# Gate rows spread over the partitions by DMA from device memory, in place of selector matmuls

## The chip, the cores and the metric

The kernel runs on one core of a Trainium2 chip. Time is the device time of one execution in microseconds (us); the number reported is the median of several executions. Engines: PE (TensorE, matmuls), DVE (VectorE), ACT (ScalarE), POOL (GpSimd) and SP (SyncE, which here only issues DMAs). They run at once, each through its own instructions in order, and wait for each other by semaphores.

## The reference

Two layers act on x of 16 x 128 tokens with 128 features. Each layer is an attention with 16 heads and then a mixture of experts. What matters here are the gates, one weight for each token and expert:

```python
# layer 0: 8 experts, two of them chosen per token
w  = softmax(masked, axis=1)
eh = silu(einsum('td,edh->teh', t, ew1) + eb1[None])
eo = einsum('teh,ehd->ted', eh, ew2) + eb2[None]
y  = t + einsum('te,ted->td', w, eo)
# layer 1: 16 experts, q, k, v and the output are each a mixture
y = einsum('nc,ech->neh', x, p)          # p is q_proj, k_proj or v_proj
q = einsum('ne,neh->nh', w, y)           # k, v likewise
z = einsum('ne,nh->enh', w, o)           # o: attention over q, k, v
out = einsum('enh,ehc->nc', z, o_proj)
```

## The kernel before

The program is seven blocks, each closed by a barrier over all engines: the first loads, then for each layer an attention, a routing block (`route`) and an experts block (`experts0`, `experts1`). Everything stays in SBUF. Tokens are treated in G = 4 groups of GW = 512 columns, features along the partitions.

**Routing.** DVE computes the gates as [token, expert] (`ex`). L797 divides by the row sum; L799 and L800 split the result in two parts of the fp32r type, high and rest, side by side in `wpad`. PE turns `wpad` with the identity (L861), and ACT and DVE copy the turned rows to `wT` (L826, L803): expert e is partition e, its rest partition E + e. L746 builds the selectors `sel0` and `sel1`, a matrix of zeros and ones for each expert.

**Spreading a gate row.** To weight 128 features of 512 tokens, the one row of gates has to stand on all 128 partitions. A matmul of the expert's selector with `wT` does this and adds high and rest (L975 in layer 0, L1140 in layer 1). The result lies in a bank of PSUM, two banks in turn (`WB`), and DVE reads it from there.

**experts0.** For each group, 16 halves v (8 experts, HC = 2 halves each). PE: three matmuls for the hidden half (the helper `three`, L875 to L877), with a selector matmul before the first half of each expert. ACT: silu into `hs` (L950). DVE: `hw = hs * WB` (L929). ACT: high part `zh` (L940). POOL: rest `zl = hw - zh` (L902). PE: three matmuls down into `Y`, four halves later. `hw` has two buffers, so product v waits for the rest of v - 2; `zh` and `zl` have four. Once per group a bias matmul opens `Y` (L965).

**experts1.** For each group a loop of 16 experts for q, k and v (below: the qkv loop): DVE weights the input (L1062), ACT takes the high part (L1113), POOL the rest (L1027), PE runs nine matmuls and the selector matmul of a later expert. The attention of the group before is threaded into it by the numbers of `ATTEND_PE` and its like. Then a loop of 16 experts for the output (the output loop): DVE weights the attention's result `oT` into two buffers `hs` (L1081), PE multiplies by `proj_o` in plain fp32 (L1231, two records in the trace each) and runs the selector matmul for two experts on. It waits for product e before both. SP only sends each finished group out (L1019). The order of each engine is written out by hand.

Of the kernel before, what the change touches and what calls it, by code (L numbers as in the profile page):

```python
# [6 lines left out]
ALU = mybir.AluOpType  # L7
# [12 lines left out]
G, GT = 4, 4  # L20
GW = GT * S
# [67 lines left out]
def setup(nc, k, a):  # L89
# [9 lines left out]
    k.sel0 = sb("sel0", [128, E0, 128], F32R)  # L99
    k.sel1 = sb("sel1", [128, E1, 128], F32R)  # L100
# [6 lines left out]
    for n in range(2):  # L107
# [34 lines left out]
              (k.eb2[0:E0, :], a["eb2"]), (k.eb2[E0:2 * E0, :], a["eb2"]),  # L142
# [73 lines left out]
def ffn_room(k, n):  # L216
# [12 lines left out]
    k.wT, k.wpad = sb("wT", [128, B * S], F32R), sb("wpad", [128, B, 128], F32R)  # L229
# [439 lines left out]
def route(nc, k, n):  # L669
# [19 lines left out]
    with nc.Block() as block:  # L689
        @block.gpsimd  # L690
# [29 lines left out]
        def _(dve):  # L720
# [21 lines left out]
            dve.memset(r2(k.wpad[:]), 0.0).then_inc(pad_r, 1)  # L742

            rows = lambda first: k.ident[:, first:first + E].unsqueeze(2).broadcast_to([128, E, 128])
            SEL = k.sel1 if n else k.sel0
            dve.tensor_tensor(SEL[:], rows(0), rows(E), ALU.add).then_inc(sel_r, 1)  # L746
# [82 lines left out]
        def _(pe):  # L829
# [29 lines left out]
            for g in range(G):  # L859
                for t in range(GT):  # L860
                    mm = pe.matmul(TR[g][:, t * S:t * S + S], k.wpad[:, g * GT + t, :], k.identr[:],  # L861
                                   start=True, stop=True)
                mm.then_inc(turned, 1)
# [16 lines left out]
def experts0(nc, k):  # L880
# [6 lines left out]
    WB, U, Y, T = k.bank[0:2], k.bank[2:4], k.bank[4], k.bank[5]  # L887
    wb_r, u_r, silu_r, hw_r, high_r, low_r, down_r, y_r, yc_r, yt_r, res_r = map(sem, (
        "wB", "up", "silu", "weighted", "high", "low", "down", "y", "y_copied", "yT", "residual"))
# [9 lines left out]
    with nc.Block() as block:  # L899
        def low(eng, v):  # L900

            eng.tensor_tensor(k.zl[v % Z][:], k.hw[v % 2][:], r2(k.zh[v % Z][:]), ALU.subtract).then_inc(low_r, 1)  # L902

# [9 lines left out]
        def _(dve):  # L913
            def body(g):
                for v in range(N):
# [9 lines left out]
                    if c == 0:  # L925
                        after(dve, wb_r, g * E0 + e + 1)
# [29 lines left out]
        def _(pe):  # L956
            def body(g):
                first, end = isinstance(g, int) and g == 0, isinstance(g, int) and g == G

                def down(v, u):  # L960
                    e, c = v // HC, v % HC
                    if v == 0:
                        if not first:
                            stand(pe, yc_r, g)
                        pe.matmul(Y[:], k.eb2[0:2 * E0, :], r2(k.wT[0:2 * E0, bass.ds(g * GW, GW)]), start=True, stop=False)  # L965
# [32 lines left out]
def experts1(nc, k, a):  # L998
# [7 lines left out]
    QKV, WB, A, M, O = k.bank[0:3], k.bank[3:5], k.bank[5], k.bank[6], k.bank[7]  # L1006
    (wb_r, z_r, high_r, low_r, used_r, qkvc_r, qkv_r, owb_r, oz_r, oused_r, s_r, max_r, nms_r, exp_r, sum_r, p_r,
     pt_r, ptc_r, vn_r, vnc_r, o_r, oc_r, oT_r, oTc_r, out_r, put_r, sent_r) = map(sem, (
        "qkv_wB", "qkv_z", "qkv_high", "qkv_low", "qkv_used", "qkv_copied", "qkv", "o_wB", "o_z", "o_used", "scores",
        "max", "neg_max", "exp", "sum", "probs", "probsT", "probsT_copied", "v_turned", "v_copied", "o", "o_copied",  # L1010
        "outT", "outT_copied", "out", "out_put", "sent"))
    N, Z = E1, 4

# [283 lines left out]
```

## Time and profile before

| | us |
|---|---|
| median of 3 runs (801.64 to 805.95) | 805.72 |
| span of the profiled execution | 802.2 |
| experts0 in it, 214.9 to 324 | 109.1 |
| experts1 in it, 545.3 to the end | 256.9 |

The span goes from the first to the last instruction of one execution. It stands within the range of the runs and 3.5 below their median. Busy time of PE is modelled and counts overlapping matmuls as busy, so the cadence of a loop, from one instruction to the same one an expert later, says more than a busy share. The median adds at most a few us around the span.

### The profile page before, as it was taken

What the parts mean: (1) busy time and instruction counts of PE and PEld (TensorE: products, weight loads), DVE (VectorE), ACT (ScalarE), POOL (GpSimd) and SP (SyncE); (2) the same over time, 40 slices, a digit from 0 to 9 for tenths busy, and PEclk for the clock granted to TensorE, in tenths of its full rate; (3) what the DMA queues carried; (4) which work ended last, traced back from release to release, by engine and by line L of the source; (5) the groups of instructions that cost most, each with busy time, mean ns of one, the idle gap of its engine ahead of it and who ended that gap; (6) DMA issues with size and microseconds to landing.
All of it is one profiled execution on the core that took longest, in us unless ns stands there. A gap on an engine that the chain in (4) does not pass through costs nothing. (4 is left out here: it accounts for less than half of the span.)

```text
span 802.2 us, 12672 instructions
## 1 busy us (share of the span) xinstructions
PE 648.3 (81%) x3619; PEld 464.2 (58%) x3634; DVE 407.5 (51%) x916; ACT 340.8 (42%) x669; POOL 370.0 (46%) x555
## 2 busy tenths in 40 slices
PE   1688899845499999478898885518989999999997
PEld 1456666523377777256665653416868658658742
DVE  2455677547544444467767663573223343343364
ACT  1256676643387787145556654202223113113210
POOL 2356565435287787545544440743545135125200
PEclk9899999976599999659979897556999999999999
DMA  2462335400000000022222220000000000000000
GB/s 83 104 194 71 74 75 141 145 16 0 1 0 2 0 0 0 23 53 67 60 61 66 63 73 14 0 0 1 1 1 1 0 14 1 0 14 1 0 14 13
DMA packets 46595, 29.00 MB, mean 36 GB/s; under 512 B 6208, under 2 KB 45136, under 8 KB 45648
## 3 DMA queue, kind: packets, MB, share of 16 engines
q1 hardware_dynamic: 46544, 28.39, 13.2%
q8 instruction: 24, 0.39, 0.2%
q14 instruction: 27, 0.22, 0.1%
HBM read 10.54 MB, written 1.05 MB: 14 GB/s over the span
## 5 line engine op out<-in xcount | busy, mean ns | idle before, releaser
L1027 POOL TENSOR_TENSOR z_low<-hw,z_high 128x512 fp32r<-128x512 f32 x64 | 81.9, 1284 | 139.5 <-ACT z_high L1113 139.5
L902 POOL TENSOR_TENSOR z_low<-hw,z_high 128x512 fp32r<-128x512 f32 x64 | 82.7, 1293 | 34.8 <-ACT z_high L940 32.9
L1113 ACT ACTIVATE z_high<-hw 128x512 fp32r<-128x512 f32 x64 | 40.2, 632 | 134.5 <-DVE hw L1062 134.4
L1062 DVE TENSOR_TENSOR hw<-tT,bank 128x512 f32<-128x512 f32 x64 | 43.6, 686 | 93.0 <-PE bank L1140 83.9
L440 DVE TENSOR_REDUCE negm<-bank 128x4 f32<-128x512 f32 x128 | 82.3, 683 | 16.8 <-PE bank L512 15.9
L385 ACT ACTIVATE pt<-bank 128x512 f32<-128x512 f32 x128 | 69.8, 595 | 35.4 <-PE bank L519 35.2
L875 PE MATMUL bank<-z_high,proj_high 128*128 128x512 f32 x192 | 77.7, 404 | 5.8 <-POOL z_low L1027 5.8
L876 PE MATMUL bank<-z_high,proj_low 128*128 128x512 f32 x192 | 77.4, 403 | 0.0
L877 PE MATMUL bank<-z_low,proj_high 128*128 128x512 f32 x192 | 77.0, 401 | 0.0
L929 DVE TENSOR_TENSOR hw<-hs,bank 128x512 f32<-128x512 f32 x64 | 44.0, 688 | 60.3 <-POOL z_low L902 47.7
L519 PE MATMUL bank<-q2exp,kd 128*128 128x512 f32 x128 | 56.2, 493 | 18.6 <-ACT pt L385 10.4
L512 PE MATMUL bank<-kexp,q 128*128 128x512 f32 x128 | 65.3, 564 | 4.6 <-DMA kexp<-kd 3.3
L1140 PE MATMUL bank<-wT,sel 128*128 128x512 f32 x128 | 60.7, 478 | 6.5 <-PEq L66 1.8
L1231 PE MATMUL bank<-hs,proj_o 128*128 128x512 f32 x128 | 65.1, 593 | 0.0
L1081 DVE TENSOR_TENSOR hs<-oT,bank 128x512 f32<-128x512 f32 x64 | 43.9, 687 | 41.3 <-PE bank L1231 31.6
L950 ACT ACTIVATE hs<-bank,eb 128x512 f32<-128x512 f32 x64 | 44.0, 688 | 24.4 <-PE bank L877 24.1
L370 POOL TENSOR_SCALAR_AFFINE_SELECT pt<-pt 128x512 f32<-128x512 f32 x64 | 38.6, 636 | 29.8 <-ACT pt L385 29.7
L519 PEld LDWEIGHTS bank<-q2exp,kd 128*128 128x128 f32 x128 | 24.8, 202 | 45.0 <-ACT pt L385 32.4
L1140 PEld LDWEIGHTS bank<-wT,sel 128*128 128x128 f32 x128 | 24.2, 191 | 43.4 <-DVE hs L1081 28.4
L875 PEld LDWEIGHTS bank<-z_high,proj_high 128*128 128x128 f32 x192 | 37.0, 193 | 16.2 <-ACT z_high L1113 7.9
L528 PE MATMUL bank<-wkv,ctxc 128*128 128x256 f32 x64 | 26.2, 498 | 22.9 <-DMA ctxc<-in_ctxT 22.9
L598 PE MATMUL bank<-identr,qpad 128*128 128x128 f32 x256 | 40.3, 305 | 4.9 <-DVE qpad L480 2.8
(197 smaller groups left out, 1368.0 us busy)
## 6 DMA issues: line engine op xcount, KB each, us to landing
kexp<-kd SPq DMA_DIRECT2D x128, 64.0 KB, 2.1
q2exp<-q SPq DMA_DIRECT2D x128, 64.0 KB, 2.1
proj<-in_proj SPq DMA_DIRECT2D x3, 1024.0 KB, 5.1
ctxc<-in_ctxT SPq DMA_DIRECT2D x32, 64.0 KB, 2.1
ew<-in_ew SPq DMA_DIRECT2D x2, 1024.0 KB
x_res<-in_x SPq DMA_DIRECT2D x1, 1024.0 KB, 4.9
proj_o<-in_proj SPq DMA_DIRECT2D x1, 1024.0 KB, 5.2
out_y<-x_res SPq DMA_DIRECT2D x4, 256.0 KB, 2.5
```

The source lines that it names most:

```text
L385: act.activation(k.pt[q][:], ST[q % 2][:], ACT.Exp, scale=SCALE).then_inc(exp_r, 1)
L440: dve.tensor_reduce(k.negm[:, par, PER * q:PER * q + PER], SC[q % 2][:].rearrange("p (h s) -> p h s", s=S), AX.X, ALU.max, negate=True).th ...
L512: pe.matmul(SC[q % 2][:], k.q1[par][:, q, :], k.kexp[par][:, q, :, :], start=n == 1, stop=True, skip_group_check=n == 0).then_inc(s_r, 1)
L519: pe.matmul(ST[q % 2][:], k.kd[(m - 1) % KD][:, q, :], k.q2exp[pp][:, q, :, :], start=True, stop=True).then_inc(st_r, 1)
L875: pe.matmul(out, wh, xh, start=first, stop=False)
L876: pe.matmul(out, wl, xh, start=False, stop=False)
L877: return pe.matmul(out, wh, xl, start=False, stop=last)
L902: eng.tensor_tensor(k.zl[v % Z][:], k.hw[v % 2][:], r2(k.zh[v % Z][:]), ALU.subtract).then_inc(low_r, 1)
L929: dve.tensor_tensor(k.hw[c][:], k.hs[c][:], WB[e % 2][:], ALU.mult).then_inc(hw_r, 1)
L1027: pool.tensor_tensor(k.zl[e % Z][:], k.hw[e % 2][:], r2(k.zh[e % Z][:]), ALU.subtract).then_inc(low_r, 1)
L1140: pe.matmul(bank[:], k.sel1[:, e, :], k.wT[:, bass.ds(g * GW, GW)], start=True, stop=True).then_inc(done, 1)
L1231: pe.matmul(O[:], k.p1[3][:, e, :], k.hs[e % 2][:], start=e == 0, stop=e == N - 1).then_inc(oused_r, 1)
```

## The change

The gates are no longer split. One instruction writes them to `wpad` in plain fp32, PE transposes them, and after the last copy to `wT` SP stores the rows of each group in device memory (`wrows`), four DMAs, and waits for all of them before the routing block ends. In the experts blocks SP fetches each row with a DMA that reads it 128 times, once for each partition, 256 KB, into one of RING = 8 buffers `wb` in SBUF. In experts0 a buffer belongs to an expert, and group g's row is fetched when group g - 1 has used its own. In experts1 the 128 uses (64 in the qkv loops, 64 in the output loops) take the buffers in turn, and a fetch waits until the use eight places earlier has been weighted. The selectors, their matmuls and the two PSUM banks are gone. DVE takes both inputs of its product from SBUF.

```diff
+    k.wrows = [nc.dram_tensor(f"wrows{n}", (G, (E0, E1)[n], GW), F32).ap() for n in range(2)]
...
+    k.wT, k.wpad = sb("wT", [128, B * S]), sb("wpad", [128, B, 128])
+    k.wb = [sb(f"wb{m}", [128, GW]) for m in range(RING)]
...
+        @block.sync
+        def _(sp):
+            sp.wait_ge(out_r, G)
+            for g in range(G):
+                sp.dma_start(k.wrows[n][g], k.wT[0:E, g * GW:(g + 1) * GW]).then_inc(rows_r, 16)
+            sp.wait_ge(rows_r, 16 * G)
...
-            dve.tensor_tensor(SEL[:], rows(0), rows(E), ALU.add).then_inc(sel_r, 1)
...
-            link(dve.tensor_tensor(ex, ex, wide(k.rn[:, 1, :]), ALU.mult))
             dve.wait_ge(pad_r, 1)
-            link(dve.tensor_copy(k.wpad[:, :, 0:E], ex))
-            dve.tensor_tensor(k.wpad[:, :, E:2 * E], ex, r2(k.wpad[:, :, 0:E]), ALU.subtract).then_inc(wpad_r, 1)
+            dve.tensor_tensor(k.wpad[:, :, 0:E], ex, wide(k.rn[:, 1, :]), ALU.mult).then_inc(wpad_r, 1)
...
+            for g in range(G):
+                for e in range(E0):
+                    if g:
+                        sp.wait_ge(hw_r, HC * ((g - 1) * E0 + e + 1))
+                    sp.dma_start(k.wb[e][:], k.wrows[0][g, e].partition_broadcast(128)).then_inc(wb_r[e], 16)
...
-                    dve.tensor_tensor(k.hw[c][:], k.hs[c][:], WB[e % 2][:], ALU.mult).then_inc(hw_r, 1)
+                    dve.tensor_tensor(k.hw[c][:], k.hs[c][:], k.wb[e][:], ALU.mult).then_inc(hw_r, 1)
...
-                            pe.matmul(WB[e % 2][:], k.sel0[:, e, :], k.wT[:, bass.ds(g * GW, GW)], start=True,
-                                      stop=True).then_inc(wb_r, 1)
...
+            def broadcast(g, e, use):
+                sp.dma_start(k.wb[use % RING][:], k.wrows[1][g, e].partition_broadcast(128)).then_inc(wb_r[use % RING], 16)
+            for use, (g, o, e) in enumerate(ORDER):
+                if use >= RING:
+                    og, oo, oe = ORDER[use - RING]
+                    sp.wait_ge(oz_r if oo else z_r, og * N + oe + 1)
+                broadcast(g, e, use)
...
-                        dve.tensor_tensor(k.hw[e % 2][:], src, WB[e % 2][:], ALU.mult).then_inc(z_r, 1)
+                        dve.tensor_tensor(k.hw[e % 2][:], src, k.wb[use % RING][:], ALU.mult).then_inc(z_r, 1)
...
-                    dve.tensor_tensor(k.hs[e % 2][:], k.oT[:], WB[e % 2][:], ALU.mult).then_inc(oz_r, 1)
+                    dve.tensor_tensor(k.hs[e % 2][:], k.oT[:], k.wb[use % RING][:], ALU.mult).then_inc(oz_r, 1)
...
-                        if e + 2 < N:
-                            qkv_weights(g, e + 2)
-                        elif g != 0:
-                            o_weights(e + 2 - N)
```

Line numbers of the changed kernel differ by a few (L929 becomes L939, L875 becomes L876, L1231 becomes L1223). DVE at the seam from the routing block of layer 0 to experts0, before: the split of the gates, then products that read a PSUM bank (`bank`).

```order
L796 RECIPROCAL rn<-rn 128x16
L797 TENSOR_TENSOR ex<-ex,rn 128x16x8
L799 CAST wpad<-ex 128x16x8
L800 TENSOR_TENSOR wpad<-ex,wpad 128x16x8
L803 CAST wT<-bank 128x512 x2
L929 TENSOR_TENSOR hw_3<-hs_3,bank 128x512 x16
```

The same place now, where `wb` is the ring in SBUF.

```order
L800 RECIPROCAL rn<-rn 128x16
L802 TENSOR_TENSOR wpad<-ex,rn 128x16x8
L805 COPY wT<-bank 128x512 x2
L690 UNCONDITIONAL_BRANCH
L922 UNCONDITIONAL_BRANCH
L939 TENSOR_TENSOR hw_3<-hs_3,wb_3 128x512 x16
```

Two small instructions have left the seam, and the product has two inputs in SBUF where it had one. PE in experts1, from one expert of the qkv loop to the next, before (`z_high`, `z_low` are `zh`, `zl`; `proj_high`, `proj_low` the weights' two parts).

```order
L877 MATMUL bank2<-z_low0_6,proj_high2_6 128x512
L1140 MATMUL bank4<-wT_6,sel1 128x512
L875 MATMUL bank0<-z_high1_6,proj_high0_6 128x512
L876 MATMUL bank0<-z_high1_6,proj_low0_6 128x512
L877 MATMUL bank0<-z_low1_6,proj_high0_6 128x512
L875 MATMUL bank1<-z_high1_6,proj_high1_6 128x512
L876 MATMUL bank1<-z_high1_6,proj_low1_6 128x512
L877 MATMUL bank1<-z_low1_6,proj_high1_6 128x512
L875 MATMUL bank2<-z_high1_6,proj_high2_6 128x512
L876 MATMUL bank2<-z_high1_6,proj_low2_6 128x512
L877 MATMUL bank2<-z_low1_6,proj_high2_6 128x512
L1140 MATMUL bank3<-wT_6,sel1 128x512
```

PE now, at the end of the first such loop that is followed by an output loop.

```order
L876 MATMUL bank2<-z_high3_6,proj_high2_6 128x512
L877 MATMUL bank2<-z_high3_6,proj_low2_6 128x512
L878 MATMUL bank2<-z_low3_6,proj_high2_6 128x512
L1223 MATMUL bank7<-hs0_6,proj_o 128x512
L1223 MATMUL bank7<-hs1_6,proj_o 128x512
```

Nine matmuls per expert stand where ten did, and one in the output loop where two did. SP, which had nothing between the loads and the four stores of the result, now has these rows in the two layers.

```order
L695 DMA wrows<-wT 8x512 x4
L912 DMA wb_3<-wrows 128x512 x32
...
L695 DMA wrows<-wT 16x512 x4
L690 UNCONDITIONAL_BRANCH
L1024 UNCONDITIONAL_BRANCH
L1031 DMA wb_6<-wrows 128x512 x64
L1028 DMA out_y<-x_res 128x512
```

The four stores of the rows stand ahead of the first fetch, with the barrier between them, and each stands on the way from the gates to the first product.

## Rows read from the trace of the kernel before

**Rows 1.** Busy us (instructions) by engine in experts0, second attention, experts1; PEclk, DMA
```profile
214.90:324.00 109.10, 107.00 (x439) 81.68 (x440) 45.81 (x67) 80.65 (x133) 82.72 (x64) 0.98 0.00 0
324.00:497.50 173.50, 136.23 (x1028) 97.89 (x1026) 110.46 (x308) 88.91 (x193) 77.51 (x203) 0.83 0.22 55
545.30:802.00 256.70, 241.02 (x944) 167.16 (x944) 98.37 (x152) 58.68 (x120) 81.95 (x64) 0.97 0.01 5
```

**Rows 2.** Costliest groups: busy us, mean ns, then idle before; the selector matmul
```profile
L1140 PE MATMUL bank<-wT,sel 128*128 128x512 f32 x128 | 60.7, 478 | 6.5 <-PEq L66 1.8
```

**Rows 3.** Timeline (start us, duration us, idle before in brackets), qkv loop of experts1
```profile
562.80 0.39 PE L1140 MATMUL bank<-wT,sel 128*128 128x512 f32 x1
563.23 0.69 DVE L1062 TENSOR_TENSOR hw<-tT,bank 128x512 f32<-128x512 f32 x1 [1.63 <-PE bank L1140]
563.95 0.63 ACT L1113 ACTIVATE z_high<-hw 128x512 fp32r<-128x512 f32 x1 [1.69 <-DVE hw L1062]
564.66 1.29 POOL L1027 TENSOR_TENSOR z_low<-hw,z_high 128x512 fp32r<-128x512 f32 x1 [1.03 <-ACT z_high L1113]
565.12 0.39 PE L1140 MATMUL bank<-wT,sel 128*128 128x512 f32 x1
```

**Rows 4.** Timeline, experts0: the selector matmuls of two experts in a row
```profile
224.78 0.39 PE L975 MATMUL bank<-wT,sel 128*128 128x512 f32 x1
227.80 0.39 PE L975 MATMUL bank<-wT,sel 128*128 128x512 f32 x1
```

**Rows 5.** Timeline, second routing block: DVE beside POOL's long instructions
```profile
523.25 0.42 DVE L763 TENSOR_TENSOR logits<-bank,rn 128x256 f32<-128x256 f32 x1 [10.13 <-PE bank L837]
523.71 1.54 DVE L764 TENSOR_TENSOR logits<-logits,sig 128x256 f32<-128x256 f32 x1
525.73 4.14 DVE L778 TENSOR_TENSOR tmp<-logits,top 128x256 f32<-128x256 f32 x1
...
524.91 4.68 POOL L713 TENSOR_TENSOR proj_low<-proj,proj_high 128x2048 fp32r<-128x2048 f32 x1
```

**Rows 6.** Timeline, from the last copy to `wT` over the barrier into experts1
```profile
543.57 0.69 DVE L803 CAST wT<-bank 128x512 fp32r<-128x512 f32 x1 [1.01 <-PE bank L861]
545.34 1.19 PE L1140 MATMUL bank<-wT,sel 128*128 128x512 f32 x2 [1.80 <-PEq L66]
546.14 1.29 DVE L1062 TENSOR_TENSOR hw<-tT,bank 128x512 f32<-128x512 f32 x2 [1.87 <-PE bank L1140]
...
547.57 2.49 POOL L1027 TENSOR_TENSOR z_low<-hw,z_high 128x512 fp32r<-128x512 f32 x2 [17.97 <-ACT z_high L1113]
```

**Rows 7.** DMA issues on SP (start, duration), then KB each and us to landing
```profile
4.68 0.43 SPq L160 DMA_DIRECT2D wo<-in_woT  x1
5.15 0.43 SPq L160 DMA_DIRECT2D bo<-in_bo  x1
...
wo<-in_woT SPq DMA_DIRECT2D x1, 64.0 KB, 2.7
bo<-in_bo SPq DMA_DIRECT2D x1, 64.0 KB, 3.5
out_y<-x_res SPq DMA_DIRECT2D x4, 256.0 KB, 2.5
```

**Rows 8.** Timeline, second routing block: POOL's wait for DVE, and the gates' end
```profile
512.83 2.90 POOL L709 TENSOR_TENSOR sim_nrm<-sim_nrm,mhalf 128x16 f32<-128x16 f32 x1 [1.64 <-DVE sim_nrm L755]
...
538.59 0.42 DVE L797 TENSOR_TENSOR ex<-ex,rn 128x256 f32<-128x256 f32 x1
...
539.85 3.49 PEld L861 LDWEIGHTS bank<-identr,wpad 128*128 128x128 f32 x16 [16.81 <-DVE wpad L800]
```

**Rows 9.** Timeline, output loop of experts1: two experts apart in the steady loop, and its last experts
```profile
634.57 1.02 PE L1231 MATMUL bank<-hs,proj_o 128*128 128x512 f32 x2
...
636.78 1.02 PE L1231 MATMUL bank<-hs,proj_o 128*128 128x512 f32 x2
...
793.16 3.00 PE L1231 MATMUL bank<-hs,proj_o 128*128 128x512 f32 x6
```

More of the change, by code:

```diff
@@ L20 @@
 G, GT = 4, 4
+RING = 8
 GW = GT * S
@@ L741, in _ @@
             norm(G - 1)
-            dve.memset(r2(k.wpad[:]), 0.0).then_inc(pad_r, 1)
-            rows = lambda first: k.ident[:, first:first + E].unsqueeze(2).broadcast_to([128, E, 128])
-            SEL = k.sel1 if n else k.sel0
-            dve.tensor_tensor(SEL[:], rows(0), rows(E), ALU.add).then_inc(sel_r, 1)
+            dve.memset(k.wpad[:], 0.0).then_inc(pad_r, 1)
             if n == 0:
@@ L860, in _ @@
                 for t in range(GT):
-                    mm = pe.matmul(TR[g][:, t * S:t * S + S], k.wpad[:, g * GT + t, :], k.identr[:],
-                                   start=True, stop=True)
+                    mm = pe.transpose(TR[g][:, t * S:t * S + S], k.wpad[:, g * GT + t, :], k.ident[:])
                 mm.then_inc(turned, 1)
@@ L886, in experts0 @@
     sem = lambda s: k.sem(f"X0_{s}")
-    WB, U, Y, T = k.bank[0:2], k.bank[2:4], k.bank[4], k.bank[5]
-    wb_r, u_r, silu_r, hw_r, high_r, low_r, down_r, y_r, yc_r, yt_r, res_r = map(sem, (
-        "wB", "up", "silu", "weighted", "high", "low", "down", "y", "y_copied", "yT", "residual"))
+    U, Y, T = k.bank[2:4], k.bank[4], k.bank[5]
+    wb_r = [sem(f"wB{m}") for m in range(RING)]
+    u_r, silu_r, hw_r, high_r, low_r, down_r, y_r, yc_r, yt_r, res_r = map(sem, (
+        "up", "silu", "weighted", "high", "low", "down", "y", "y_copied", "yT", "residual"))
     N = E0 * HC
@@ L964, in down @@
                             stand(pe, yc_r, g)
-                        pe.matmul(Y[:], k.eb2[0:2 * E0, :], r2(k.wT[0:2 * E0, bass.ds(g * GW, GW)]), start=True, stop=False)
+                        pe.matmul(Y[:], k.eb2[0:E0, :], k.wT[0:E0, bass.ds(g * GW, GW)], start=True, stop=False)
                     pe.wait_ge(low_r, u + 1)
@@ L1005, in experts1 @@
     sem = lambda s: k.sem(f"X1_{s}")
[L1006 to L1007 removed]
+    QKV, A, M, O = k.bank[0:3], k.bank[5], k.bank[6], k.bank[7]
+    wb_r = [sem(f"wB{m}") for m in range(RING)]
+    (z_r, high_r, low_r, used_r, qkvc_r, qkv_r, oz_r, oused_r, s_r, max_r, nms_r, exp_r, sum_r, p_r,
      pt_r, ptc_r, vn_r, vnc_r, o_r, oc_r, oT_r, oTc_r, out_r, put_r, sent_r) = map(sem, (
[L1009 removed]
+        "qkv_z", "qkv_high", "qkv_low", "qkv_used", "qkv_copied", "qkv", "o_z", "o_used", "scores",
         "max", "neg_max", "exp", "sum", "probs", "probsT", "probsT_copied", "v_turned", "v_copied", "o", "o_copied",
@@ L1012, in experts1 @@
     N, Z = E1, 4
+    ORDER = [(g - o, o, e) for g in range(G + 1) for o in range(2) if 0 <= g - o < G for e in range(N)]
+    place = {what: use for use, what in enumerate(ORDER)}
     with nc.Block() as block:
@@ L1016, in _, with send @@
         def _(sp):
-            with sp.Fori(0, G) as g:
-                stand(sp, put_r, g + 1)
-                sp.dma_start(a["out"][:, bass.ds(g * GT, GT), :], k.x[:, bass.ds(g * GT, GT), :]).then_inc(sent_r, 16)
+            def send(g):
+                sp.wait_ge(put_r, g + 1)
+                sp.dma_start(a["out"][:, g * GT:(g + 1) * GT, :], k.x[:, g * GT:(g + 1) * GT, :]).then_inc(sent_r, 16)
+            def broadcast(g, e, use):
[5 more added lines that the diff above has]
+                broadcast(g, e, use)
+                if o == 0 and e == N - 1 and g >= 2:
+                    send(g - 2)
+            send(G - 2)
+            send(G - 1)
             sp.wait_ge(sent_r, 16 * G)
@@ L1137, in _ @@
             tile = lambda x, t: x[:, t * S:t * S + S]
-            def weights(bank, e, g, done):
-                pe.matmul(bank[:], k.sel1[:, e, :], k.wT[:, bass.ds(g * GW, GW)], start=True, stop=True).then_inc(done, 1)
-            def qkv_weights(g, e):
-                if e >= 2 or g < 2:
-                    after(pe, z_r, g * N + e - 1)
-                weights(WB[e % 2], e, g, wb_r)
             def attend(g, stage):
```

39 lines of the change are left out of this document (10 added, 29 removed).

## The prediction

> **What bounds the kernel now.** I read the busy time by stage first [rows 1]. In experts0 and experts1 PE is busy for 107.0 of 109.1 us and 241.0 of 256.7, at a granted clock of 0.98 and 0.97, so a matmul taken from PE there looks like time gained. DMA is idle in both. The costliest groups say how much: the selector matmuls of experts1 alone count 60.7 us of busy time [rows 2]. That is not their price, since neighbouring matmuls overlap. The cadence gives it. In the qkv loop an expert takes 565.12 - 562.80 = 2.32 us for ten matmuls, 0.232 each [rows 3]. In experts0 an expert takes 227.80 - 224.78 = 3.02 us for thirteen, 0.232 each again [rows 4]. PE is full in both loops. The qkv timeline also shows the chain that feeds PE: DVE 0.69, ACT 0.63, POOL 1.29, each starting 0.03 to 0.08 after the one before ends [rows 3]. In the output loop two experts take 636.78 - 634.57 = 2.21 us, 1.10 each [rows 9].
>
> The second reading decides this case. Look at DVE in the routing block while POOL runs its long subtractions [rows 5]. L763 reads one input from PSUM and one from SBUF and takes 0.42 us. L764, of the same size but with both inputs in SBUF, takes 1.54, and L778 takes 4.14. L764 ends at 525.25; if its own work is 0.42, it began at 524.83, just as POOL went to its next instruction at 524.91. L778 ends at 529.87, and POOL at 529.59. So a DVE product with both inputs in SBUF waits for the end of POOL's running instruction when that one reads SBUF too, and then needs what it needs alone; it ends 0.28 us after POOL, for 256 columns. A product with one input in PSUM does not wait. The change turns every gate product (64 in experts0, 64 in each kind of loop of experts1) from the second kind into the first, beside POOL's 1.29 us subtractions.
>
> **Storing the rows.** SP issues four stores after the last copy to `wT`. Issues follow each other by 5.15 - 4.68 = 0.47 us, and a store to device memory lands 2.5 us after its issue [rows 7]: 3 x 0.47 + 2.5 = 3.9 us, all of it ahead of the barrier, where nothing else is left to run. The stores here are smaller (32 KB and less against 256), which may take some tenths off; the longest landing in the rows, 3.5, makes it 4.9. Twice: **+7.8** (7 to 10).
>
> **Routing.** L746 in the second routing block held up POOL, which waited 1.64 us for L755 behind it, and the matmuls wait for POOL [rows 8]: -1.6. From L797 to PE's start there are 539.85 - 538.59 = 1.26 us for three instructions [rows 8]; one remains, some 0.47: -0.8, and about -0.6 in layer 0, where the rows are half as long. In layer 0 L746 lies beside ACT and PE. The transposes in plain fp32 in place of fp32r I take at nothing: they have the same size and number, and either sign of some tenths. Together **-3.0**.
>
> **The first fetch.** In experts1 the first product starts at 546.14, 0.8 after the barrier, behind a selector matmul [rows 6]. Now it waits for a fetch. The nearest row is `bo`, also one row read for all 128 partitions: 3.5 us [rows 7]; from 545.3 this gives 548.8, +2.7. In experts0 the first product also stands behind PE's first three matmuls and a silu, which hide most of it; between 0 and 2.7 I take 0.6. Together **+3.3** (1 with 2.5 us a landing).
>
> **experts0.** Without the selector PE wants 12 x 0.232 = 2.79 us per expert in place of 3.02. But each expert has two products and two subtractions, and product v + 2 waits for subtraction v. When that ends, POOL's next subtraction is ready and starts at once (two in 2.49 us, so 1.25 each [rows 6]), while the product still has a semaphore to pass. It then stands behind 1.25 us of POOL. From POOL's end: 0.28 + 0.27 (256 more columns: 0.69 in [rows 3] less 0.42 in [rows 5]) = 0.55 to the product's end; 0.03 and ACT's 0.63; 0.08 and two subtractions, 2.49. That is 3.78 us per expert, 0.76 above 3.02, and 32 x 0.76 = **+24**. What is late next is everything behind POOL: PE gets its operands late and idles for a quarter. Bounds: if the two engines only alternate without a gap, 2 x (1.25 + 0.53) = 3.56, +17; if ACT's silu (about as long as its high part) gets in ahead once per expert, about 4.1, +34.
>
> The Trainium skill, SBUF — State Buffer, section "Who interferes with whom", says that a VectorE instruction with two SBUF inputs contends with a GpSimd instruction that reads SBUF, and that the one that comes second is blocked for the whole of the other. By that reading product and subtraction never overlap at all, as an estimate 2 x (0.69 + 1.29) = 3.96 us and +30 where the rows give 3.78 and +24; [rows 5] agree with the block and show that DVE's start-up is hidden behind it.
>
> **qkv loops.** PE wants 9 x 0.232 = 2.09 us, 0.23 less, for 64 experts: -14.8. POOL and DVE need 3.78 / 2 = 1.89 of it (2.05 at the upper bound), so PE stays the later, by 0.2 or by almost nothing. The threaded attention adds DVE and ACT work to the chain, for which I give back 1.8: **-13** (-15 to -5).
>
> **Output loops.** POOL is mostly idle there, so the port costs nothing. The selector goes, but the product waits for the matmul two before. At the end of the kernel three experts run without a selector: six records in 3.00 us [rows 9], of which the last matmul's two take the usual 1.02, so (3.00 - 1.02) / 2 = 0.99 per expert in place of 1.10: 60 x 0.11 = 6.6, less a little at the seams: **-6** (-15 if PE gained the whole 0.23, 0 if nothing).
>
> **Fetching.** 32 and 128 fetches of 256 KB. `bo` is issued 0.47 after `wo` and lands 1.27 after it (5.15 + 3.5 against 4.68 + 2.7 [rows 7]), so one such fetch of 128 rows occupies the queue for some 1.3 us, if the number of rows counts and not their length, which is four times that of `bo`. Against 3.8 us per expert in experts0, 2.1 in the qkv loops and 1.0 in the output loops, with eight loaded ahead, 1.3 is hidden: zero. If bytes count, it is 5.1.
>
> The Trainium skill, SBUF — State Buffer, section "Summary: rules for kernel authors", gives 358 GB/s between device memory and SBUF, as an estimate 0.7 us per fetch, which would be hidden by more; no row shows a fetch of this size from one row.
>
> **Sum:** 7.8 - 3.0 + 3.3 + 24 - 13 - 6 = +13.1. On the profiled span of 802.2 this is 815; the median of the runs is 3.5 higher, and there the sum gives 805.7 + 13.1 = 818.8. Lowest ends: 7 - 3 + 1 + 17 - 15 - 15 = -8, 798. Highest: 10 - 3 + 3.3 + 34 - 5 - 0 = +39, 845.
>
> **Rivals.**
> The *faster* side: the products do not wait for POOL. For it speaks that a subtraction here takes 1.29 us and not 4.5, so that a product could find gaps. Then experts0 is set by PE's 2.79 or the chain, which in experts1 starts its third product 548.9 - 546.1 = 2.8 after its first (POOL's first subtraction ends there [rows 6]): -0.22 x 32 = -7, and the sum is 7.8 - 3.0 + 3.3 - 7 - 13 - 6 = -18: 788. Against it stand both long waits of [rows 5]. It decides when a product waits under 0.1 us on average. Halfway, with some 12 us paid in experts0, the kernel comes out even, 805.
>
> *Much slower*: the fetches are the bound. experts1 would take about 240 us, and 128 fetches fill this from 1.9 us each. At 2.5 us it takes 320, and the kernel some 900; at 5.1 more than 1,200. For it speaks the late landing of `bo`, against it that `bo` is the last of ten loads and could have been held up by the others.
>
> *That the clock falls.* In the second attention PE is busy for 136.2 of 173.5 us, a share of 0.79, and the granted clock is 0.83 of full, so at the lower of its levels (1.2 in place of 2.4 GHz) for a third of the time [rows 1]. PE in experts0 would be busy for a like share. Since POOL then sets the pace, a slower PE costs little until an expert needs over 3.8 us; a third at 5.6 us would add up to 0.6 per expert, 19 at most. I keep it inside the range and give it no case.
>
> **Chances.** Port waits as reckoned, 819: 0.60. Even, 805: 0.12. Faster, 788: 0.14. Fetch-bound, 830 upward: 0.14. I tell faster from slower at 0.5%, 4 us, about what a measurement of this kernel can tell: below 801.7 or above 809.8. Faster takes its case and the low edge of the first, 0.18; same 0.14; slower 0.68. For 8 in 10 the range runs from 796 to 846; outside lie the faster case and most of the fetch-bound one.
>
> **What would show it.** In experts0 the product's mean should rise from 0.69 to above 1.2 us, with the wait inside its duration, the cadence of an expert should be near 3.8, and PE's busy share fall. In the qkv loops the cadence should be near 2.1 and in the output loops near 1.0. SP should issue four stores 0.47 apart and the barrier come 3.9 later than now. If products stay at 0.69, the port is the step that failed. If DVE waits for DMA in experts1 after its first product, the fetches are. If PE's matmuls in experts0 stand some 0.46 apart, twice 0.232, it is the clock.

## The result, and the profile after

The changed kernel takes 827.1 us (median of 4 runs, 822.6 to 827.7) where the kernel before takes 805.8 (4 runs, 801.6 to 810.3): 1.024 times as long, 95% interval 1.019 to 1.029. Its profiled span is 825.7 us, 23.5 more than before. The medians lie 21.3 apart.

Busy time by stage of the changed kernel (window, its length, then busy us and instructions of PE, PEld, DVE, ACT and POOL; last the granted clock, DMA share and GB/s). The first line is a moment at the start of experts0 in which the fetches keep the DMA engines full (share 1.02). The five behind it are the end of the first attention with the first routing, experts0, the second attention, the second routing and experts1.

```profile
226.00:229.80 3.80, 3.80 (x13) 2.15 (x12) 2.23 (x2) 2.31 (x5) 2.51 (x2) 0.93 1.02 348
...
170.00:221.50 51.50, 20.99 (x99) 13.92 (x91) 30.38 (x76) 15.75 (x21) 19.32 (x15) 0.60 0.01 2
221.50:362.30 140.80, 114.70 (x408) 79.33 (x408) 68.84 (x68) 78.45 (x133) 82.51 (x65) 0.90 0.19 60
362.30:537.90 175.60, 141.61 (x1024) 101.72 (x1024) 108.53 (x307) 89.06 (x193) 78.07 (x203) 0.78 0.22 55
537.90:585.30 47.40, 16.23 (x66) 13.59 (x66) 26.61 (x80) 9.50 (x11) 25.53 (x17) 0.50 0.01 3
585.30:825.70 240.40, 216.10 (x816) 144.21 (x816) 118.21 (x152) 58.12 (x120) 85.06 (x64) 0.95 0.46 145
```

The same stages of the kernel before, cut at the same instructions:

```profile
214.90:326.00 111.10, 107.35 (x440) 81.79 (x440) 46.50 (x68) 80.65 (x133) 82.72 (x65) 0.98 0.00 0
326.00:498.70 172.70, 135.88 (x1024) 97.77 (x1024) 109.77 (x307) 88.92 (x194) 77.50 (x203) 0.83 0.23 56
498.70:545.30 46.60, 16.25 (x66) 13.82 (x66) 29.54 (x83) 9.48 (x11) 25.46 (x17) 0.50 0.00 0
```

Stage by stage: up to experts0 221.5 - 214.9 = +6.6; experts0 140.8 - 111.1 = +29.7; second attention 175.6 - 172.7 = +2.9; second routing +0.8; experts1 240.4 - 256.9 = -16.5. They add up to +23.5. Not all of it is the change: 4.1 of the first +6.6 lie in the first attention (see the part on the prediction), and the +2.9 of the second attention is about what two executions of one kernel differ by: e8 and e11 below, the same kernel, took 174.9 and 172.5 us there. Experts0 is where the kernel lost, and PE shows it as idle time: 114.7 of 140.8 us busy where it was 107.4 of 111.1.

Why, in the steady loop of experts0 (timeline of the changed kernel; then the product's and the subtraction's line with shortest, median and longest ns and first and last start):

```profile
242.74 2.27 DVE L939 TENSOR_TENSOR hw<-hs,wb 128x512 f32<-128x512 f32 x2 [1.55 <-POOL z_low L904]
246.57 1.67 DVE L939 TENSOR_TENSOR hw<-hs,wb 128x512 f32<-128x512 f32 x1 [1.56 <-POOL z_low L904]
...
245.15 2.54 POOL L904 TENSOR_TENSOR z_low<-hw,z_high 128x512 fp32r<-128x512 f32 x2 [1.29 <-ACT z_high L950]
...
L939 DVE TENSOR_TENSOR hw<-hs,wb x64: 677/692/1775, 224.6 to 354.1; 128x512 f32<-128x512 f32 x64
L904 POOL TENSOR_TENSOR z_low<-hw,z_high x64: 1260/1288/1606, 226.1 to 356.1; 128x512 fp32r<-128x512 f32 x64
```

An expert takes 246.57 - 242.74 = 3.83 us. Its first product begins at 246.57 and ends at 248.24, 0.55 us after POOL's pair ends at 247.69: it has waited about a microsecond inside its own duration. The second does not wait; its last 0.60 us show in the pair's 2.27. The median (692 ns) hides this; the mean, 1.07 us in the table of groups, and the longest do not. In the trace 25 of the 64 products start while a subtraction runs, and each of the 25 ends 0.55 us after it.

The stores and the first fetch, in layer 1 of the changed kernel (answers to [rows 6]):

```profile
580.45 0.69 DVE L805 COPY wT<-bank 128x512 f32<-128x512 f32 x1 [1.01 <-PE bank L863]
581.16 1.73 SPq L695 DMA_DIRECT2D wrows<-wT  x4
585.29 8.72 SPq L1031 DMA_DIRECT2D wb<-wrows  x12
588.59 1.34 DVE L1084 TENSOR_TENSOR hw<-tT,wb 128x512 f32<-128x512 f32 x2 [7.45 <-DMA wb<-wrows]
```

From the copy's end (581.14) to the first instruction behind the barrier, here SP's first fetch, it is 4.15 us, before 545.34 - 544.26 = 1.08; from the barrier to the first product 3.30, before 0.80.

The two loops of experts1 (timeline of the changed kernel; answers to [rows 3] and [rows 9]):

```profile
614.54 0.69 DVE L1084 TENSOR_TENSOR hw<-tT,wb 128x512 f32<-128x512 f32 x1 [1.25 <-POOL z_low L1048]
616.48 0.69 DVE L1084 TENSOR_TENSOR hw<-tT,wb 128x512 f32<-128x512 f32 x1 [1.25 <-POOL z_low L1048]
618.48 0.69 DVE L1084 TENSOR_TENSOR hw<-tT,wb 128x512 f32<-128x512 f32 x1 [1.31 <-POOL z_low L1048]
620.56 0.69 DVE L1084 TENSOR_TENSOR hw<-tT,wb 128x512 f32<-128x512 f32 x1 [1.39 <-POOL z_low L1048]
...
671.43 0.69 DVE L1104 TENSOR_TENSOR hs<-oT,wb 128x512 f32<-128x512 f32 x1 [0.17 <-PE bank L1223]
672.55 0.69 DVE L1104 TENSOR_TENSOR hs<-oT,wb 128x512 f32<-128x512 f32 x1 [0.43 <-PE bank L1223]
673.41 0.69 DVE L1104 TENSOR_TENSOR hs<-oT,wb 128x512 f32<-128x512 f32 x1 [0.17 <-PE bank L1223]
```

A qkv expert takes 1.94 us while DVE and POOL work off what is ready and 2.08 once PE sets the pace, an output expert (673.41 - 671.43) / 2 = 0.99. The output loops can be taken out of the stage by the times of their first and last `proj_o` matmul (the last two loops as one): 76.0 us in all before and 70.1 now, -5.9. The rest of the stage, from the first product on, falls from 180.0 to 167.0 us.

One more thing stands at the seam between two groups of experts0 (PE of the changed kernel; duration, and idle time before in brackets):

```profile
257.83 0.40 PE L878 MATMUL bank<-tT_low,ew_high 128*128 x1
261.21 2.06 PE L975 MATMUL bank<-wT,eb 8*128 x2 [2.99 <-ACT yT L955]
263.21 0.80 PE L876 MATMUL bank<-z_high,ew_high 128*128 128x512 f32 x1
263.80 0.63 PE L877 MATMUL bank<-z_high,ew_low 128*128 128x512 f32 x1
264.23 0.63 PE L878 MATMUL bank<-z_low,ew_high 128*128 128x512 f32 x1
...
260.50:264.30 3.80, 3.09 (x5) 1.40 (x6) 0.69 (x1) 1.51 (x3) 2.87 (x2) 0.52 0.19 69
```

PE idles for 3 us, since it waits for the copy of the last group's output, which waits for the late subtractions. The granted clock falls to half in that time (0.52 over 260.5 to 264.3, last line), and PE works on at the lower level, 1.2 GHz, 0.43 us from one matmul to the next, until 267.2. The same happens at all three seams. The kernel before waits at its seams too, but its granted clock stays at full from the first subtraction (219.5) to the last (320.6).

### The profile page after: what moved, and what is told of

Same layout as the page of the kernel before. It is cut to its first block and busy times, and to the rows that moved or that the text cites. A ratio compares the mean times of both kernels' runs of the same rounds, so it can differ in the third digit from the quotient of the medians.

```text
span 825.7 us, 12475 instructions
## 1 busy us (share of the span) xinstructions
PE 637.5 (77%) x3474; PEld 444.2 (54%) x3474; DVE 446.0 (54%) x910; ACT 338.2 (41%) x669; POOL 373.8 (45%) x555
## 5 line engine op out<-in xcount | busy, mean ns | idle before, releaser
L1048 POOL TENSOR_TENSOR z_low<-hw,z_high 128x512 fp32r<-128x512 f32 x64 | 85.1, 1343 | 126.2 <-ACT z_high L1136 126.1
L904 POOL TENSOR_TENSOR z_low<-hw,z_high 128x512 fp32r<-128x512 f32 x64 | 82.5, 1306 | 66.7 <-ACT z_high L950 66.7
L939 DVE TENSOR_TENSOR hw<-hs,wb 128x512 f32<-128x512 f32 x64 | 66.3, 1068 | 69.6 <-POOL z_low L904 44.7
L1084 DVE TENSOR_TENSOR hw<-tT,wb 128x512 f32<-128x512 f32 x64 | 62.2, 1000 | 63.0 <-POOL z_low L1048 55.5
L876 PE MATMUL bank<-z_high,proj_high 128*128 128x512 f32 x192 | 79.3, 413 | 20.7 <-POOL z_low L1048 20.7
L1136 ACT ACTIVATE z_high<-hw 128x512 fp32r<-128x512 f32 x64 | 39.6, 631 | 115.8 <-DVE hw L1084 104.1
L1223 PE MATMUL bank<-hs,proj_o 128*128 128x512 f32 x128 | 64.8, 631 | 2.5 <-DVE hs L1104 1.8
L1104 DVE TENSOR_TENSOR hs<-oT,wb 128x512 f32<-128x512 f32 x64 | 43.7, 691 | 33.3 <-PE bank L1223 33.3
L950 ACT ACTIVATE z_high<-hw 128x512 fp32r<-128x512 f32 x64 | 40.0, 626 | 36.8 <-DVE hw L939 36.7
L876 PEld LDWEIGHTS bank<-z_high,proj_high 128*128 128x128 f32 x192 | 37.2, 194 | 31.9 <-ACT z_high L1136 15.0
L599 PE MATMUL bank<-identr,qpad 128*128 128x128 f32 x256 | 42.5, 316 | 5.3 <-DVE qpad L481 3.2
L1223 PEld LDWEIGHTS bank<-hs,proj_o 128*128 128x128 f32 x128 | 20.3, 192 | 43.0 <-DVE hs L1104 35.5
```

What stands on the lines that cost most here:

```text
L876: pe.matmul(out, wh, xh, start=first, stop=False)
L939: dve.tensor_tensor(k.hw[c][:], k.hs[c][:], k.wb[e][:], ALU.mult).then_inc(hw_r, 1)
L1048: pool.tensor_tensor(k.zl[e % Z][:], k.hw[e % 2][:], r2(k.zh[e % Z][:]), ALU.subtract).then_inc(low_r, 1)
L1084: dve.tensor_tensor(k.hw[e % 2][:], src, k.wb[use % RING][:], ALU.mult).then_inc(z_r, 1)
L1223: pe.matmul(O[:], k.p1[3][:, e, :], k.hs[e % 2][:], start=e == 0, stop=e == N - 1).then_inc(oused_r, 1)
```

## The experiments

Each ran beside the kernel before; the ratio is to that, with its 95% interval. Shown are the lines that differ from the changed kernel unless another is named.

**e1: the product reads PSUM.** On top of the changed kernel, in experts0, with `HS = k.bank[0:2]`:

```
-  dve.tensor_tensor(k.hw[c][:], k.hs[c][:], k.wb[e][:], ALU.mult)
+  dve.tensor_tensor(k.hw[c][:], HS[c][:], k.wb[e][:], ALU.mult)
-  act.activation(k.hs[c][:], U[c][:], ACT.Silu, ...)
+  act.activation(HS[c][:], U[c][:], ACT.Silu, ...)
```

> The changed kernel, but in experts0 ScalarE writes its silu into the two PSUM banks that the selector matmuls left free, so the gate product reads PSUM and SBUF in place of two SBUF tiles. Fetches, stores and everything else stay. Theory (the product waits for POOL's running subtraction because both read SBUF): no product takes longer than 0.70 us, the expert falls from 3.83 us to the later of PE's 12 x 0.232 = 2.79 and ACT's 2 x (0.69 + 0.62) = 2.62, so about 2.8 to 2.9; 30 us less in experts0, PE at full clock there again, and the kernel near 797 where the changed one has 827.1, so below the kernel before. Rival A (PE has too little work and its clock falls, whatever DVE does): products of 0.69, but stretches at half clock stay and the kernel stays above 815. Rival B (the fetches' writes to SBUF hold up the product): products stay at 1.6 us every second time and the kernel stays at 827.

Measured: 793.8 us, ratio 0.987 (0.981 to 0.993). Timeline, and the two lines as above:

```profile
231.69 0.69 DVE L939 TENSOR_TENSOR hw<-bank,wb 128x512 f32<-128x512 f32 x1 [0.94 <-POOL z_low L904]
232.91 0.69 DVE L939 TENSOR_TENSOR hw<-bank,wb 128x512 f32<-128x512 f32 x1 [0.53 <-POOL z_low L904]
234.55 0.69 DVE L939 TENSOR_TENSOR hw<-bank,wb 128x512 f32<-128x512 f32 x1 [0.95 <-POOL z_low L904]
...
L939 DVE TENSOR_TENSOR hw<-bank,wb x64: 683/692/693, 220.2 to 320.1; 128x512 f32<-128x512 f32 x64
L904 POOL TENSOR_TENSOR z_low<-hw,z_high x64: 1264/1292/1308, 221.7 to 321.5; 128x512 fp32r<-128x512 f32 x64
```

No product waits any more (longest 693 ns), the expert takes 234.55 - 231.69 = 2.86 us, and from the first to the last subtraction it is 99.8 us in place of 130.0. The fetches are all still there, so rival B falls. The granted clock over this stretch is 0.96 in place of 0.90. Most of it came back when the products stopped waiting, so it was not the first cause; of rival A this much is left, that two of the seams still have 3.4 us at half clock each. Products and subtractions now run side by side: in the trace 61 of the 64 products share time with a subtraction, and neither is longer for it (at most 693 and 1308 ns). In the changed kernel no product that started during a subtraction ended before it.

**e2 and e3: each layer undone.** Layer 0 (e2) or layer 1 (e3) with the routing's gates and the experts' function of the kernel before, the other as changed.

> The changed kernel with layer 0 undone: routing and experts0 of layer 0 are those of the kernel before (selector matmuls, no stores, no fetches), layer 1 is that of the changed kernel. In the two profiles experts1's side gained 256.9 - 240.4 = 16.5 us while everything up to the end of experts0 lost 35.5 us (last subtraction at 320.6 before, 356.1 after). Theory: the parts add up, so this is 827.1 - 35.5 = 791.6 us, 14 below the kernel before, with experts0 at 3.02 us per expert. Rival (gain and loss belong together: experts1 is only quicker because of something that the longer experts0 brings, or a clock that shifts between them): above 800.

> The changed kernel with layer 1 undone: routing and experts1 of layer 1 are those of the kernel before, layer 0 (routing and experts0) is that of the changed kernel. Theory: experts1's 16.5 us come back, and the stores and the slower first fetch of layer 1 go; 827.1 + 16.5 - 2.2 (store 4.15 less the routing's gain of some 2) = 841. Together with the kernel that undoes layer 0 the two differences against the changed kernel should add up to its whole distance from the kernel before, -21.3. Rival (layer 1 gains nothing by itself): 825 to 830.

Measured: e2 789.5 us, ratio 0.981 (0.975 to 0.987); e3 841.6, ratio 1.043 (1.036 to 1.051). 0.981 x 1.043 = 1.024, the ratio of the whole change: the two layers add up. The change is a gain in layer 1 and a loss in layer 0, as expected (791.6 and 841).

**e4: what a fetch costs.**

```
-  sp.dma_start(k.wb[use % RING][:], ...)
+  for to in (k.spare, k.wb):
+      sp.dma_start(to[use % RING][:], ...)
```

> The changed kernel, but in experts1 every gate row is fetched twice, once into a spare ring that nobody reads, before the one that is used; 256 fetches of 256 KB in place of 128. My forecast took 1.3 us per fetch, by row count. Then two take 2.6 us per expert, 128 x 2.6 = 333 us against a stage of 240: the kernel near 920. The changed profile's first fetches speak for bytes instead: 303 to 348 GB/s while eight are in flight, so 0.75 to 0.85 us each. Then two take 1.5 to 1.7, below a qkv expert's 2.08, and a ring of eight that is full carries an output loop of 16 uses at 0.99 (8 + 16/1.6 = 18 fetched in 16 us): hidden, only the first row lands later, 828 to 834.

Measured: 834.7 us, ratio 1.037 (1.032 to 1.043). DVE's waits in experts1 (us in all, times, longest), then a stretch of the first loop:

```profile
DVE hw L1087 <- DMA wb<-wrows: 14.0, 7, 9.1
DVE hs L1107 <- DMA wb<-wrows: 9.9, 15, 1.4
...
592.00:632.00 40.00, 35.48 (x143) 28.89 (x144) 15.14 (x18) 10.09 (x16) 21.72 (x16) 0.88 0.98 330
```

128 more fetches cost 7.6 us by the medians, 11 by the ratios (1.037 against 1.024), and not 93. All 256 are issued between 588.1 and 823.1 us, so one takes 0.92 us at most on average, and not 1.3. With the DMA engines full (a share of 0.98) they move 330 GB/s here, and 348 in the first row of the result: 262,144 B / 348 GB/s = 0.75 us per fetch. The upper end of the expectation (834) was passed by a little: the output loops waited 9.9 us, which I had put at nothing.

**e5: stores early.** On top of e1; `out_r` counts ScalarE's copies and `rows_r` now VectorE's:

```
-  sp.wait_ge(out_r, G)
   for g in range(G):
-      sp.dma_start(k.wrows[n][g], ...).then_inc(rows_r, 16)
-  sp.wait_ge(rows_r, 16 * G)
+      sp.wait_ge((out_r, rows_r)[g % 2], g // 2 + 1)
+      sp.dma_start(k.wrows[n][g], ...).then_inc(k.rows_in[n][g], 16)
```

and `sp.wait_ge(k.rows_in[n][g], 16)` ahead of each group's first fetch.

> The kernel with ScalarE's silu in PSUM, and besides each of the four stores is issued as soon as its own copy to wT is done, and the wait for their landing moves from the end of the routing to the first fetch of each group on SP, behind the barrier. The changed profile has 4.15 us from the last copy's end (581.14) to the fetches (585.29) and 4.55 in layer 0. Theory (all of it stood between the last copy and the barrier): 8 us less, 793.8 - 8 = 786. Rival (the first fetch is late for another reason, so the wait only moves from the barrier to the first product): 793 to 794, with the first product 7 us after the last copy as before.

Measured: 786.5 us, ratio 0.978 (0.973 to 0.984), 7.3 less than e1. Timeline in layer 1:

```profile
540.73 2.96 SPq L696 DMA_DIRECT2D wrows<-wT  x4
542.67 0.69 DVE L805 COPY wT<-bank 128x512 f32<-128x512 f32 x1 [1.01 <-PE bank L863]
544.83 4.29 SPq L1032 DMA_DIRECT2D wb<-wrows  x9
547.93 0.69 DVE L1087 TENSOR_TENSOR hw<-tT,wb 128x512 f32<-128x512 f32 x1 [4.56 <-DMA wb<-wrows]
```

From the last copy's end to the first product it is 547.93 - 543.36 = 4.57 us in place of 588.59 - 581.14 = 7.45, 2.9 less. In layer 0 the way from the last copy to the first subtraction is 2.7 shorter than in e1, so 5.6 in both layers, against 7.3 between the medians and 8 expected. The barrier itself keeps 1.5 us.

**e6: the idle seam filled.** Matmuls that nobody reads, ahead of `stand(pe, yc_r, g)` in experts0:

```
+  for _ in range(12):
+      pe.matmul(k.bank[0][:], k.ew1h[:, 0, 0:128], k.th[:, 0:GT, :], start=True, stop=True)
```

> The changed kernel with 36 more matmuls, whose result nobody reads: in experts0, at the start of groups 1 to 3, TensorE does twelve of them before it waits for the copy of the last group's output, where it now idles for 3.0 us and then runs its next nine at 0.43 us apiece in place of 0.23. Theory (the idle stretch of 3 us is what the clock falls on): they take 12 x 0.23 = 2.8 us inside the idle time, the nine come at full clock, 9 x 0.2 = 1.8 us less per group: 827.1 - 5.4 = 821.7, faster with more work. The expert's 3.83 us stays as it is, since POOL and VectorE set it. Rival (the clock falls for another reason): half-clock stretches at the seams stay, and the twelve take 5.2 us at that clock, 2 us more than the idle time, three times: 833.

Measured: 817.1 us, ratio 1.015 (1.010 to 1.021), by the medians 10 less than the changed kernel, by the ratios 7. The same seam, the window of all of experts0's groups, and the subtractions:

```profile
254.39 2.90 PE L975 MATMUL bank<-tT_high,ew_high 128*128 128x512 f32 x12
257.57 1.11 PE L977 MATMUL bank<-wT,eb 8*128 x2 [0.28 <-ACT yT L955]
258.62 0.51 PE L876 MATMUL bank<-z_high,ew_high 128*128 128x512 f32 x1
...
222.00:347.00 125.00, 109.80 (x429) 75.80 (x427) 70.45 (x66) 75.13 (x129) 83.48 (x64) 0.99 0.19 61
...
L904 POOL TENSOR_TENSOR z_low<-hw,z_high x64: 1264/1288/1850, 222.4 to 346.4; 128x512 fp32r<-128x512 f32 x64
```

With 36 more matmuls the stage is faster. The granted clock of experts0 is 0.99, and the subtractions run over 124.0 us in place of 130.0: 6.0 for the seams, 5.4 expected. So the half-clock stretches followed PE's idle time, and cost 6 us in experts0. The rest of the difference is not the edit's: in the profiles the first subtraction already starts 3.7 us earlier (222.4 against 226.1), ahead of all that the edit touches, and from the last one on both kernels take the same time.

**e7: e2 with layer 1's stores early.**

> Selector matmuls in layer 0 and fetched rows in layer 1, as measured at 789.5, with layer 1's stores issued after their own copies and awaited behind the barrier. Theory: 4 us less, 785.4. Rival (the wait only moves to the first product): 789 to 790.

Measured: 783.3 us, ratio 0.974 (0.966 to 0.981). It is 6.2 us below e2's median where 4 was expected; the two intervals overlap, so the size stays rough, but the rival (789 to 790) lies at the edge of e7's runs (780.3 to 790.2).

**e8 and e11: two output banks.** On top of e5, the bias matmul and the down products of a group go to `Y[g % 2]`, and PE waits for the copy of the group before the last (`after(pe, yc_r, g - 1)`) in place of the last.

> The kernel with the silu in PSUM and early stores, and in experts0 the groups' outputs go by turns to two PSUM banks, so that TensorE starts a group's bias matmul without waiting for the copy of the last group's; the group loop is written out for that. In the profile with the silu in PSUM three products at the first seam take 7.7 us where they take 4.3 elsewhere: 0.97 of waiting for the copy, 1.0 for the two bias records, the rest half clock after the wait. Theory (wait and half clock go, the bias stays): 2.4 us at each of two seams and 1 at the third: 786 - 5.8 = 780. Rival (TensorE waits at the seam for POOL's last subtractions anyway, the copy only hid it): 785 to 786.

> The version with silu in PSUM, early stores and two output banks once more, as it is, beside the one with tT in PSUM on the same chip and in more rounds, since those two lie within 3 us. From its first measurement: 780.9, 3% below the kernel before (0.9707, 0.966 to 0.976).

Measured: e8 780.9 us, ratio 0.971 (0.966 to 0.976); e11, the same kernel, 778.0, 0.969 (0.965 to 0.972). Subtractions of e11:

```profile
L902 POOL TENSOR_TENSOR z_low<-hw,z_high x64: 1267/1294/1304, 217.5 to 312.8; 128x512 fp32r<-128x512 f32 x64
```

95.3 us in place of e1's 99.8, so 4.5 of the 5.8 expected; in e8's profile the same subtractions run over 93.8, 6.0 less. Writing out the group loop came with it and was not tried alone.

**e9: the subtraction in halves.** In experts0 of the changed kernel, with `at` one half of the columns:

```
-  eng.tensor_tensor(k.zl[v % Z][:], ...).then_inc(low_r, 1)
+  for half in range(2):
+      low = eng.tensor_tensor(k.zl[v % Z][:, at], ...)
+  low.then_inc(low_r, 1)
```

> The changed kernel, but POOL does each of experts0's subtractions in two instructions of 256 columns. Theory (a product waits for the end of POOL's running instruction, not of its work): the instruction ahead of the first product of each expert lasts some 0.65 us in place of 1.29, so that product takes near 1.0 us in place of 1.58 and the expert 3.2 to 3.5 us in place of 3.83; 10 to 20 us less in experts0, 807 to 817. Rival (VectorE gets its turn only when POOL has nothing ready to run): the products stay at 1.58 and over, the expert at 3.83 or, with two more starts of POOL, 3.9 to 4.0: 827 to 832.

Measured: 825.7 us, ratio 1.027 (1.023 to 1.030): no gain. Timeline of DVE and POOL (the line at 240.33 is one half by itself), and POOL's line:

```profile
234.56 1.11 DVE L942 TENSOR_TENSOR hw<-hs,wb 128x512 f32<-128x512 f32 x1 [1.42 <-POOL z_low L906]
236.37 0.69 DVE L942 TENSOR_TENSOR hw<-hs,wb 128x512 f32<-128x512 f32 x1 [0.70 <-POOL z_low L906]
238.48 1.11 DVE L942 TENSOR_TENSOR hw<-hs,wb 128x512 f32<-128x512 f32 x1 [1.42 <-POOL z_low L906]
240.29 0.69 DVE L942 TENSOR_TENSOR hw<-hs,wb 128x512 f32<-128x512 f32 x1 [0.70 <-POOL z_low L906]
...
231.16 9.03 POOL L906 TENSOR_TENSOR z_low<-hw,z_high 128x256 fp32r<-128x256 f32 x9
240.33 1.26 POOL L906 TENSOR_TENSOR z_low<-hw,z_high 128x256 fp32r<-128x256 f32 x1
...
L906 POOL TENSOR_TENSOR z_low<-hw,z_high x128: 718/740/1259, 225.2 to 357.2; 128x256 fp32r<-128x256 f32 x128
```

The product does get in after one half (1.11 us, as the theory has it; the rival would have left it at 1.6). But now POOL waits for DVE: a half takes 0.72 alone and up to 1.26, nine of them 9.03 us, and the expert 238.48 - 234.56 = 3.92. The half that starts at 240.33, 0.04 after a product, ends at 241.59, 0.61 after the product's end. The wait goes both ways, whoever comes second waits for the first one's instruction. My expectation had only one way in it. The changed kernel had the other way too, at its seams: there a subtraction started 0.2 us after a product and took 1.6 us, the longest of its line. Halving has a price of its own besides, since two halves take 2 x 0.72 = 1.44 us where one subtraction took 1.29. The profile's busy share turns this round: POOL looks busy all the time (116 us for this line in the table of groups), and by an estimate from 128 x 0.72 = 92 some 24 of it are waiting.

**e10: the qkv products read PSUM too.** On top of e8; `TT` are two free banks that ScalarE fills with the group's `tT`:

```
-  dve.tensor_tensor(k.hw[e % 2][:], src, k.wb[use % RING][:], ALU.mult)
+  dve.tensor_tensor(k.hw[e % 2][:], TT[g % 2][:], k.wb[use % RING][:], ALU.mult)
```

> The version with silu in PSUM, early stores and two output banks, and besides the qkv products of experts1 read the group's tT from one of two PSUM banks, which ScalarE fills by one copy of 512 columns per group. In the changed profile these 64 products take 1.00 us on average (62.2 us) where 0.69 is their own work, so 20 us of waiting. Theory (TensorE's nine matmuls, 2.08 us, set the pace of the qkv loop, the waits lie beside them): the products all fall to 0.69 and the kernel gains at most what the chain is late at the loops' starts, 0 to 3 us, so 778 to 781 beside 780.9. Rival (the waits reach TensorE): 10 us and more, 771 or less.

Measured: 777.4 us, ratio 0.966 (0.963 to 0.969), beside 778.0 and 0.969 (0.965 to 0.972) for e11 on the same chip: no difference clear of the noise. The products' group and PE's longest waits in experts1, first of e10:

```profile
L1086 DVE TENSOR_TENSOR hw<-bank,wb 128x512 f32<-128x512 f32 x64 | 43.5, 689 | 72.2 <-POOL z_low L1049 66.8 <-DMA wb<-wrows 5.4
...
PE bank L876 <- POOL z_low L1049: 18.0, 6, 8.4
```

and of e11:

```profile
L1084 DVE TENSOR_TENSOR hw<-tT,wb 128x512 f32<-128x512 f32 x64 | 62.1, 998 | 60.2 <-POOL z_low L1048 55.3 <-DMA wb<-wrows 4.9
...
PE bank L876 <- POOL z_low L1048: 18.1, 6, 8.5
```

The products' own time fell by 18.6 us, which was waiting, and PE's waits for the subtractions did not move: in experts1 the same wait costs nothing that these runs can tell. DVE only waits before its products now (72.2 us in place of 60.2), while PE's nine matmuls set the pace.

## Why the prediction was right, point by point

The forecast, 819, lay 8 us under the result; the sign was right and the mechanism was the one named. The sum was +13.1 us; the medians say +21.3 and the profiled spans +23.5. In the spans two things make up most of the distance: experts0, 5 us too small, and 7.0 us that the spans show in the two attentions, which the sum did not have and which no run ties to the change.

- **experts0**, said +24, with the first fetch +24.6: measured +29.7. The wait is as reckoned, down to the 0.55 us from POOL's end to the product's; the cadence 3.83 (said 3.78), and e1 takes it away. Mis-sized was what lies between the groups. I multiplied 32 experts by a steady difference: 32 x (3.83 - 3.02) = 25.9. The remaining 3.8 lie in the main at the seams: an idle PE, then half clock. Filling them gave back 6.0 (e6). That this is more than 3.8 is no contradiction, since the kernel before loses at its seams too: its subtractions run over 320.6 - 219.5 = 101.1 us, where 31.5 steady experts would be 95. The clock, which I had kept inside the range without a case, belonged in the sum, and at the seams, not spread over the experts.
- **qkv loops**, said 2.09 and -13, **output loops** 0.99 and -6, **first fetch** of layer 1 +2.7, together -16.3: measured 2.08 and -13.0, 0.99 and -5.9, and +2.5 (3.30 against 0.80), together -16.4, by the stage -16.5. That the wait for POOL is hidden in the qkv loop is shown by e10.
- **Storing**, said +7.8: 3.5 in layer 0 (4.55 us from the last copy to the first fetch, before 1.04 to the first matmul) and 3.1 in layer 1, +6.6. The four stores were issued within 1.7 us, as said. The landing was shorter than the 2.5 of the large stores [rows 7]: from the last issue to the fetch behind the barrier it is 585.3 - 582.5 = 2.8 us, and without the 1.08 that the barrier took before, as an estimate, 1.7.
- **Routing**, said -3.0: in layer 1 the stage grew by 0.8 with 3.1 of stores in it, so -2.3, as the sum's -1.6 and -0.8. In layer 0 the stage is longer by 2.5 with 3.5 of stores, so -1.0. Together -3.3. The remaining 4.1 of the first +6.6 lie in the attention ahead of the routing, whose code the change does not touch; the first centring `t` starts between 174.1 and 182.6 us in the profiles of all these kernels, at 174.6 and 174.1 in the two of one kernel (e8, e11).
- **Fetching**, said hidden: right (DVE waits for a fetch once in each layer, the first one), but not for my reason. I took 1.3 us from the number of rows; it is bytes, 0.75 us. The Trainium skill, SBUF — State Buffer, section "Summary: rules for kernel authors", gave 358 GB/s between device memory and SBUF, and the trace's 348 agrees. My price was too high by a factor of 1.7, and with it the chance of 0.14 for the fetch-bound rival was too high.
- **The rivals.** Products that do not wait (788): that is e1, built on purpose, and 793.8. It missed 788 by experts0: its expert takes 2.86 us as the rival has it (2.8), but the stage is 110.2 us in e1's profile, 0.9 less than before and not 7, with idle time and half clock left at two seams. Its condition did not hold in the change.
- **Second attention**, not in the sum: +2.9 us, at a granted clock of 0.78 in place of 0.83. It took 171.2 to 172.7 us at 0.83 in the three kernels with selectors in layer 0 (before, e2, e7) and 174.8 to 176.5 in eight with fetched rows there, which looks like an effect of the change. But e10 and e11 have fetched rows too and took 171.9 and 172.5 us at 0.83 and 0.82, and e8, the same kernel as e11, took 174.9 at 0.80. So it varies from one execution to the next of one kernel, and whether the change has a part in it stays open.

The Trainium skill, SBUF — State Buffer, section "Who interferes with whom", says that such instructions contend for an exclusive lock, and that the order of issue decides which of the two is blocked. By e9 the trace agrees in both directions. The estimate of 3.96 us per expert that I drew from it came out 0.13 high, and 0.14 is what the blocked product saves: it ends 0.55 us after POOL where it needs 0.69 alone. That its start-up runs while it waits is my reading of these two numbers.

## What to carry to other kernels

Before a VectorE operand moves from PSUM to SBUF, look at what POOL does meanwhile: in these runs a DVE product with both inputs in SBUF and a POOL subtraction on SBUF held each other off, and with one input in PSUM they did not. What that costs depends on who sets the pace, and the durations of before tell it: put product and subtraction one after the other and compare with PE. In experts0 that is 2 x (0.69 + 1.29) = 3.96 us per expert against PE's 2.79, and the stage lost 30 us; in the qkv loop it is 1.98 against 2.09, and experts1 gained 16; so change the one stage and not the other (e2), or give the product another PSUM operand (e1). In such a loop look at the mean and the longest duration, not the median, and look at the seams between groups as well as at the steady cadence. The fastest median here is e10's, 777.4 us, though e11 (778.0) cannot be told from it. e10 keeps the fetched rows, puts one operand of each product of experts0 and of the qkv loops into a PSUM bank that the change had freed, stores early and takes away PE's wait for the last group's copy: 0.966 of the kernel before.

## What the runs showed that I had not expected

- POOL's busy time contains its waits for DVE: the same 256 columns took 0.72 to 1.26 us (e9), so the group's 116 us overstate the work in it, by an estimate of 24.
- 36 matmuls whose result nobody reads made the stage that they stand in 6 us faster (e6): without them 3 us of idle PE were followed by some 6 us at half clock, three times.
- The second attention took 174.9 us in one execution and 172.5 in another of the same kernel (e8, e11), with a granted clock of 0.80 and 0.82. A difference of 3 us in a stage that a change does not touch is not yet an effect.
- Fetches of a row to all 128 partitions keep the DMA engines full, at 348 GB/s with up to eight in flight, from a source row of only 2 KB each.
